# Wq's first half asked for on ScalarE's queue, 9 warm-up matmuls in place of 12, and a new written order of all engines, in a two-layer graph attention kernel on 8 cores

## The chip, the cores and the metric

The kernel runs on the 8 cores of one Trainium2 chip. Each core takes 2 of the 16 batches whole, and no core talks to another. The time is the device time of the slowest core in microseconds (us). The engines of a core are PE (TensorE, matrix products), DVE (VectorE), ACT (ScalarE), POOL (GpSimd) and SP (SyncE, which here only asks for transfers).

## The reference, cut to what matters

x is (16, 512, 256), adj is (16, 512, 512) of 0 and 1 (about 1 in 64 is a 1), all weights are 256 x 256.

```python
# layer 0: attention with 8 heads of 32, masked by adj
q, k, v = x @ Wq + bq, x @ Wk + bk, x @ Wv + bv
logits = where(adj > 0, q.k / sqrt(32), -1e9)        # 16 x 8 x 512 x 512
x = layernorm(x + relu((softmax(logits) @ v) @ Wo + bo))
# layer 1: additive graph attention, one head
h = x @ W.T;  e = leaky_relu((h @ a1) + (h @ a2).T, 0.2)
x = layernorm(x + elu(softmax(where(adj == 0, -1e9, e)) @ x))
```

## The kernel before

**Tiles.** A core has 2 batches of 512 rows, each cut into 4 row tiles of 128. A row tile and one half of the heads (4 of 8) make a unit, so there are 16 units and 64 score tiles of 128 x 512. A unit goes through these steps. PE writes the four score tiles of the unit into four PSUM banks (`scores`, L470; I call the 16 calls scores(0) to scores(15), and what PE does from one to the next a group). DVE adds the mask, scales, and takes the row maximum (`maximum`, L815). ACT takes the exponential and its row sum (`weights`, L642). PE turns each of the four 128 x 128 blocks of the result (`turn`, L482), ACT or DVE copies the turned tile out of PSUM (`take_turned`, L653 on ACT, L826 on DVE), and PE multiplies with v (`weigh`, L503; one call covers a pair of units and is cut into two halves, which have places of their own). The row sums are inverted by DVE (`invert`), widened by POOL (`widen`), turned by PE (`spread_scales`, L515) and applied by DVE (`normalise`, L844), after which PE projects with Wo (`project_out`, L525 and L529).

DVE then adds the residual (`residual`), takes mean and variance, POOL raises the variance to the power -1/2 (`power1`, L360), DVE normalises (`normalise1`, L879) and takes two sums a row (`columns`, L892), from which layer 1 is made: PE spreads one of the sums over all partitions (`spread_f2`, L573, once a batch), ACT makes the leaky scores (`leaky`, L702), DVE masks them (`score_graph`, L904), ACT takes exponentials (`weights_graph`, L711), PE turns them (`turn_graph`, L585), ACT copies (`take_graph`, L722), PE sums (`sum_graph`, L598), ACT makes both parts of elu (`elu_parts`, L733 and L734), and DVE adds, takes statistics and normalises (`elu`, `residual2`, `statistics2`, `variance2`, `deviation2`, `normalise2`, L920 to L957), with `power2` (L366) on POOL in between. SP stores each finished tile (`store`, L279), in the order of the tiles.

**What sets the order.** Nothing is scheduled by a tool when the kernel runs: each engine's program is a loop over places, and a table says which call stands at which place, such as `PE_TURN` for `turn` or `DVE_NORMAL2` for `normalise2`. Semaphores between the engines do the waiting. Scores(u+1) waits until DVE has taken all four maxima of unit u (L467). The other users of PSUM on PE (turned tiles, projections, scales, graph) go around a ring of three banks, in the order of the tables, and a use waits until the use three places back has been read (`open_bank`, L379). The exponentials go round 8 buffers, so a maximum waits for the turn eight tiles before (L813).

**The start.** SP asks for transfers in the order of its lines (L282 to L304): x turned (first half of its features), half of Wq, half of Wk, second half of x turned, and so on. ACT asks for two bias columns (L736, L737). PE first multiplies a tile of ones 12 times (L604, the warm-up), then makes the first halves of q and k as soon as their data are there (`project_first`, L396), with four tiny products that sort the bias columns between the two (`sort_bias`, L431).

```python
pe.wait_ge(ones_done, 1)
for _ in range(WARM_UPS):
    pe.matmul(o_bank[:, 0:P], ones[:], ones[:], start=True, stop=True)
project_first()
for m in range(PE_PLACES):
    keep_warm(m)
    scores(place_of(m, PE_SCORES))
```

Of the kernel before, what the change touches and what calls it, by code (L numbers as in the profile page):

```python
# [13 lines left out]
P = 128  # L14
# [29 lines left out]
PE_SUM = (127, 129, 132, 133, 136, 138, 140, 141)
ACT_PLACES = 155
ACT_EXP = (1, 2, 3, 5, 7, 9, 10, 13, 14, 15, 17, 19, 20, 21, 23, 25, 31, 33, 36, 38, 39, 42, 43, 44, 45, 46, 47, 50,
           51, 52, 53, 56, 57, 58, 59, 63, 65, 66, 68, 69, 72, 73, 76, 80, 81, 84, 85, 87, 89, 90, 91, 93, 97, 98,
           99, 101, 105, 110, 111, 114, 115, 116, 118, 120)
ACT_TAKE = (-1, 4, 6, 8, 11, 12, -1, 16, 18, 22, -1, 27, 28, 29, 30, 34, 35, -1, 40, -1, -1, 48, 49, -1, -1, -1, 54,
            -1, -1, 60, 61, -1, 64, 67, -1, -1, 70, 71, 74, 75, 78, 79, 82, 86, 88, 92, 95, 96, 100, -1, 102, 103,  # L50
            104, -1, -1, 112, 113, -1, -1, 117, 119, 121, -1, 125)
ACT_QK = (-1, 0, 37, 55)
ACT_SCALES = (32, 41, 62, 77, 94, 106, 123, 129)
ACT_FOLD = (24, 83)
ACT_BO = (26,)
# [9 lines left out]
DVE_MASK = (0, 6)  # L65
# [12 lines left out]
DVE_BO = (30,)  # L78
# [948 lines left out]
```

## Time and profile before

| what | value |
|---|---|
| median of 2 runs | 132.77 us (132.7 to 132.84) |
| the profiled execution | 132.32 us |
| its span, first to last instruction, slowest core | 130.3 us (cores: 129.5 to 130.3) |
| PE busy | 122.1 us, 94% of the span |
| DVE busy | 101.1 us, 78% |
| ACT busy | 97.9 us, 75% |
| POOL busy | 45.1 us, 35% |
| chain that ended last, on PE | 85% of the span |

The profile is of the slowest core (core 5 here); the trace has all eight. Matmuls are pipelined, so the duration of one is not the time that it takes from the engine; how far apart groups of them stand in the chain is. What stands in the span's 130.3 us and what in the 2.0 us around it (132.32 less 130.3) is kept apart below.

### The profile page before, as it was taken

What the parts mean: (1) busy time and instruction counts of PE and PEld (TensorE: products, weight loads), DVE (VectorE), ACT (ScalarE), POOL (GpSimd) and SP (SyncE); (2) the same over time, 40 slices, a digit from 0 to 9 for tenths busy, and PEclk for the clock granted to TensorE, in tenths of its full rate; (3) what the DMA queues carried; (4) which work ended last, traced back from release to release, by engine and by line L of the source; (5) the groups of instructions that cost most, each with busy time, mean ns of one, the idle gap of its engine ahead of it and who ended that gap; (6) DMA issues with size and microseconds to landing.
All of it is one profiled execution on the core that took longest, in us unless ns stands there. A gap on an engine that the chain in (4) does not pass through costs nothing.

```text
span 130.3 us, 2960 instructions; the slowest of 8 cores (129.5 to 130.3 us)
## 1 busy us (share of the span) xinstructions
PE 122.1 (94%) x959; PEld 81.8 (63%) x959; DVE 101.1 (78%) x327; ACT 97.9 (75%) x240; POOL 45.1 (35%) x57
## 2 busy tenths in 40 slices
PE   6999999999999999999999999999999999889910
PEld 6932466675645564658659684566876688668800
DVE  0003897996688696957979999999998788999982
ACT  4004687989997989649798994999999746998620
POOL 3004299320580000340039994870033021321331
PEclk9999999999999999999999999999999999999995
DMA  2788999820000000000000000000000000011213
GB/s 72 159 237 151 238 259 284 277 77 3 0 0 0 5 0 0 0 0 5 3 0 0 0 5 0 3 0 8 0 3 5 0 0 0 0 40 43 76 49 121
DMA packets 6619, 6.91 MB, mean 53 GB/s; under 512 B 1067, under 2 KB 5068, under 8 KB 6604
## 3 DMA queue, kind: packets, MB, share of 16 engines
q1 hardware_dynamic: 6316, 6.72, 18.8%
q8 instruction: 8, 0.13, 0.5%
q14 instruction: 7, 0.06, 0.1%
q10 hardware_dynamic: 288, 0.00, 0.1%
HBM read 5.67 MB, written 1.05 MB: 52 GB/s over the span
## 4 chain that ended last, share of the span: by engine, by line
PE 85%; DVE 4%; ACT 4%; issue 3%; POOL 1%; POOLq 1%; ACTq 0%; DVEq 0%
PE ring L482 23%; PE score_bank L470 13%; PE o_bank L503 12%; PE ring L598 7%; PE ring L392 6%; PE ring L427 5%; PE o_bank L604 4%; PE ring L529 4%; PE ring L453 4%; PE ring L515 2%; PE ring L585 2%; DVE probs L815 2%; ACT adj_in L702 1%; ACT adj_in L711 1%; POOL rstd L366 1%
## 5 line engine op out<-in xcount | busy, mean ns | idle before, releaser
L815 DVE CUSTOM_DVE_ANT_0 probs<-score_bank,mask_a 128x512 f32<-128x512 f32 x64 | 41.4, 685 | 9.5 <-issue 4.8
L642 ACT ACTIVATE probs<-probs,shift 128x512 f32<-128x512 f32 x64 | 45.8, 719 | 1.5 <-DVE shift L815 1.4
L482 PEld LDWEIGHTS ring<-ident,probs 128*128 128x128 f32 x256 | 28.6, 141 | 11.6 <-issue 8.7
L482 PE MATMUL ring<-ident,probs 128*128 128x128 f32 x256 | 34.3, 276 | 0.1
L653 ACT COPY pT<-ring 128x512 f32<-128x512 f32 x44 | 24.5, 583 | 5.1 <-PE ring L482 4.7
L470 PE MATMUL score_bank<-k_f,q_f 32*128 32x512 f32 x128 | 18.2, 640 | 0.1
L503 PE MATMUL o_bank<-pT,v 128*32 128x256 f32 x256 | 16.9, 385 | 0.0
L598 PE MATMUL ring<-rows,g_pT 128*128 128x256 f32 x64 | 15.1, 382 | 0.9 <-ACT g_p L734 0.6
L352 POOL TENSOR_SCALAR mask_g<-adj_in 128x512 bf16<-128x512 int32 x8 | 15.4, 1930 | 0.6
L330 POOL COPY rden_wide<-rden 128x128 f32<-128x128 f32 x16 | 4.4, 291 | 28.4 <-DVE rden L833 28.0
L826 DVE COPY pT<-ring 128x512 f32<-128x512 f32 x20 | 13.5, 683 | 0.9 <-PE ring L482 0.8
L598 PEld LDWEIGHTS ring<-rows,g_pT 128*128 128x128 f32 x64 | 11.7, 190 | 2.8 <-ACT g_p L734 0.8
L344 POOL TENSOR_SCALAR mask_a<-adj_in 128x512 bf16<-128x512 int32 x6 | 11.6, 1926 | 5.3 <-DMA adj_in<-in_adj 4.9
L360 POOL TENSOR_TENSOR rstd<-var,minus_half 128x1 f32<-128x1 f32 x8 | 5.1, 631 | 23.5 <-DVE var L872 23.4
L503 PEld LDWEIGHTS o_bank<-pT,v 128*32 128x32 f32 x256 | 6.8, 109 | 9.6 <-issue 5.1
L642 ACT ACTIVATION_READ_ACCUMULATOR probs<-probs,shift 128x1 f32 x64 | 12.3, 193 | 0.0
L366 POOL TENSOR_TENSOR rstd<-var,minus_half 128x1 f32<-128x1 f32 x8 | 5.3, 666 | 14.2 <-DVE var L950 14.2
L778 DVE TENSOR_SCALAR k_f<-ring,bias_f 128x512 f32<-128x512 f32 x2 | 1.5, 750 | 10.8 <-PE ring L392 10.5
L529 PE MATMUL ring<-wo,oT 128*128 128x256 f32 x32 | 8.3, 382 | 0.0
L470 PEld LDWEIGHTS score_bank<-k_f,q_f 32*128 32x128 f32 x128 | 5.0, 183 | 4.4 <-issue 4.0
L453 PE MATMUL ring<-wv,xT_in 128*128 128x256 f32 x32 | 7.6, 381 | 0.0
L892 DVE CUSTOM_DVE_ANT_0 f_junk<-rows,w 128x256 f32<-128x256 f32 x16 | 6.3, 430 | 0.5 <-DVE rows L879 0.4
(92 smaller groups left out, 160.7 us busy)
## 6 DMA issues: line engine op xcount, KB each, us to landing
adj_in<-in_adj SPq DMA_DIRECT2D x8, 256.0 KB, 8.3
xT_in<-in_xT SPq DMA_DIRECT2D x4, 256.0 KB, 7.5
rows<-in_x SPq DMA_DIRECT2D x2, 512.0 KB, 9.1
out_x<-g_p SPq DMA_DIRECT2D x4, 128.0 KB, 2.1
out_x<-adj_in SPq DMA_DIRECT2D x4, 128.0 KB, 1.8
wq<-in_Wq SPq DMA_DIRECT2D x2, 128.0 KB, 5.9
wk<-in_Wk SPq DMA_DIRECT2D x2, 128.0 KB, 4.9
wv<-in_Wv SPq DMA_DIRECT2D x1, 256.0 KB, 8.0
```

The costliest lines, as they stand in the source:

```text
L344: pool.tensor_scalar(mask_a[b][:, t, :], adj_in[b][:, t, :], 0.0, NEG, ALU.is_le, ALU.mult).then_inc(pool_masks, 1)
L352: pool.tensor_scalar(mask_g[b][:, t, :], adj_in[b][:, t, :], 0.0, NEG, ALU.is_equal, ALU.mult).then_inc(graph_masks, 1)
L453: mm = pe.matmul(dst, xT_in[b][:, c, (2 * i + t) * P:(2 * i + t + 1) * P], wv[:, c, :], start=(c == 0), stop=(c == FT - 1))
L470: pe.matmul(score_bank[j][:], q_f[b][g][mine, t * P:(t + 1) * P], k_f[b][g][mine, :], start=True, stop=True).then_inc(s_ready, 1)
L482: mm = pe.transpose(bank[:, t * P:(t + 1) * P], probs[n % PROB_BUFS][:, t * P:(t + 1) * P], ident[:])
L503: mm = pe.matmul(o_bank[HD * j:HD * (j + 1), :], v[b][:, t, h * HD:(h + 1) * HD], pT[w % 2][:, j, t, :], start=(t == 0), stop=(t == NT - 1))
L529: mm = pe.matmul(bank, oT[pair % 2][:, g, half * P:(half + 1) * P], wo[:, g, :], start=False, stop=(g == G - 1))
L598: mm = pe.matmul(bank[:, 0:D], g_pT[t % 2][:, m, :], rows[b][:, m, :], start=(m == 0), stop=(m == NT - 1))
L642: act.activation(masked, masked, ACT.Exp, scale=-1.0, bias=shift[:, n:n + 1], accum_out=den[:, u, j:j + 1]).then_inc(exp_done, 1)
L653: act.copy(pT[w % 2][:, j, :, half * P:(half + 1) * P], bank_of("turn", 0, n)[:].rearrange("p (t q) -> p t q", t=NT)).then_inc(act_took, 1)
L815: dve.tensor_tensor_reduce(probs[n % PROB_BUFS][:], score_bank[j][:], mask_a[b][:, t, :], -SCALE, BIG, ALU.add, ALU.min, shift[:, n:n + 1] ...
L826: dve.tensor_copy(pT[w % 2][:, j, :, half * P:(half + 1) * P], bank_of("turn", 0, n)[:].rearrange("p (t q) -> p t q", t=NT)).then_inc(dve_ ...
```

## The change

The transfer of Wq's first half is asked for by ACT, ahead of its two bias columns, and SP's list is one entry shorter. The products that sort the bias columns come one step later. There are 9 warm-up products. All tables of places are new.

```diff
-WARM_UPS = 12
+WARM_UPS = 9
...
-PE_SCORES = (1, 5, 10, 15, 21, 28, 34, 41, 49, 56, 66, 73, 80, 87, 95, 105)
+PE_SCORES = (1, 4, 11, 17, 24, 32, 38, 44, 50, 60, 66, 73, 82, 90, 97, 105)
...
-DVE_NORMAL2 = (174, 177, 184, 188, 189, 195, 196, 197)
+DVE_NORMAL2 = (177, 183, 186, 194, 196, 197, 198, 199)
...
             sp.dma_start(xT_in[0][:, 0, :], xT[0, 0:P, :]).then_inc(d_xT[0][0], 16)
-            sp.dma_start(wq[:, :, 0:P], Wq.rearrange(by_feature, p=P)[:, :, 0:P]).then_inc(d_wq[0], 16)
             sp.dma_start(wk[:, :, 0:P], Wk.rearrange(by_feature, p=P)[:, :, 0:P]).then_inc(d_wk[0], 16)
...
                         if c == FT - 1:
                             mm.then_inc(qk_ready, 1)
-                    if c == 0:
-                        sort_bias()
+                            if i == 0:
+                                sort_bias()
...
+            act.dma_start(wq[:, :, 0:P], Wq.rearrange("(c p) n -> p c n", p=P)[:, :, 0:P]).then_inc(d_wq[0], 16)
             act.dma_start(bias_in[:, 0, :], bq).then_inc(d_bias, 16)
             act.dma_start(bias_in[:, 1, :], bk).then_inc(d_bias, 16)
```

Three places show what the new tables do. The lines of the changed kernel are one or two lower than before (L470 is now L469, and so on).

PE from its start up to the third set of scores, before (`o_bank<-ones` is the warm-up, `wq` and `wk` with `xT_in` are the projections of the first batch, `ident,probs` are turned tiles):

```order
L604 MATMUL o_bank<-ones 128x128 x12
L392 MATMUL ring<-xT_in,wq 32x512 x4
L392 MATMUL ring<-xT_in,wk 32x512 x4
L436 MATMUL o_bank<-bias_in,ident 32x4 x4
L392 MATMUL ring<-xT_in,wq 32x512 x4
L392 MATMUL ring<-xT_in,wk 32x512 x12
L470 MATMUL score_bank<-k_f,q_f 128x512 x4
L392 MATMUL ring<-xT_in,wq 32x512 x8
L482 MATMUL ring<-ident,probs 128x128 x8
L470 MATMUL score_bank<-k_f,q_f 128x512 x4
L482 MATMUL ring<-ident,probs 128x128 x8
L453 MATMUL ring<-wv,xT_in 128x256 x4
```

and in the changed kernel:

```order
L603 MATMUL o_bank<-ones 128x128 x9
L391 MATMUL ring<-xT_in,wq 32x512 x4
L391 MATMUL ring<-xT_in,wk 32x512 x4
L391 MATMUL ring<-xT_in,wq 32x512 x4
L435 MATMUL o_bank<-bias_in,ident 32x4 x4
L391 MATMUL ring<-xT_in,wk 32x512 x12
L469 MATMUL score_bank<-k_f,q_f 128x512 x4
L452 MATMUL ring<-wv,xT_in 128x256 x8
L469 MATMUL score_bank<-k_f,q_f 128x512 x4
L391 MATMUL ring<-xT_in,wq 32x512 x8
L481 MATMUL ring<-ident,probs 128x128 x20
L469 MATMUL score_bank<-k_f,q_f 128x512 x4
```

The two projections of v for the first batch stand right behind the first scores now, ahead of the last piece of q and of every turned tile.

PE at its end, from the second batch's spread sums on, before (`ident,f_col` is `spread_f2`, `ident,g_p` and `ident,adj_in` are turned graph tiles of the first and second batch, `rows,g_pT` is `sum_graph`):

```order
L573 MATMUL score_bank<-ident,f_col 128x128 x4
L585 MATMUL ring<-ident,g_p 128x128 x4
L598 MATMUL ring<-rows,g_pT 128x256 x8
L585 MATMUL ring<-ident,adj_in 128x128 x8
L598 MATMUL ring<-rows,g_pT 128x256 x4
L585 MATMUL ring<-ident,adj_in 128x128 x4
L598 MATMUL ring<-rows,g_pT 128x256 x4
L585 MATMUL ring<-ident,adj_in 128x128 x4
L598 MATMUL ring<-rows,g_pT 128x256 x8
```

and in the changed kernel:

```order
L572 MATMUL score_bank<-ident,f_col 128x128 x4
L584 MATMUL ring<-ident,g_p 128x128 x4
L597 MATMUL ring<-rows,g_pT 128x256 x4
L584 MATMUL ring<-ident,adj_in 128x128 x4
L597 MATMUL ring<-rows,g_pT 128x256 x4
L584 MATMUL ring<-ident,adj_in 128x128 x4
L597 MATMUL ring<-rows,g_pT 128x256 x4
L584 MATMUL ring<-ident,adj_in 128x128 x4
L597 MATMUL ring<-rows,g_pT 128x256 x4
L584 MATMUL ring<-ident,adj_in 128x128 x4
L597 MATMUL ring<-rows,g_pT 128x256 x8
```

The first turned tile of the second batch now stands between the last two sums of the first batch, and the turned tiles and sums alternate from there.

DVE at its end, before (`L957` is `normalise2`: its four tiles of the first batch are called g_p, those of the second adj_in; `stats` and `mv` are the statistics):

```order
L937 BN_STATS stats<-adj_in 128x6
L944 BN_AGGR mv<-stats 128x2
L950 TENSOR_SCALAR var<-mv 128x1
L944 BN_AGGR mv<-stats 128x2
L950 TENSOR_SCALAR var<-mv 128x1
L920 SCALAR_TENSOR_TENSOR adj_in<-adj_in,rows 128x256
L930 SCALAR_TENSOR_TENSOR adj_in<-adj_in 128x256
L937 BN_STATS stats<-adj_in 128x6
L944 BN_AGGR mv<-stats 128x2
L950 TENSOR_SCALAR var<-mv 128x1
L957 TENSOR_SCALAR adj_in<-adj_in,mv,rstd 128x256 x3
```

and in the changed kernel:

```order
L937 BN_STATS stats<-adj_in 128x6
L944 BN_AGGR mv<-stats 128x2
L950 TENSOR_SCALAR var<-mv 128x1
L944 BN_AGGR mv<-stats 128x2
L950 TENSOR_SCALAR var<-mv 128x1
L920 SCALAR_TENSOR_TENSOR adj_in<-adj_in,rows 128x256
L930 SCALAR_TENSOR_TENSOR adj_in<-adj_in 128x256
L937 BN_STATS stats<-adj_in 128x6
L957 TENSOR_SCALAR g_p<-g_p,mv,rstd 128x256
L944 BN_AGGR mv<-stats 128x2
L950 TENSOR_SCALAR var<-mv 128x1
L957 TENSOR_SCALAR adj_in<-adj_in,mv,rstd 128x256 x4
```

Before, the last tile of the first batch and the first tile of the second were normalised further up, ahead of these rows. Now the one stands between the last tile's statistics and their aggregate and the other at the very end, so the stores of five tiles, where it was three, are released there.

## Rows read from the trace of the kernel before

**Rows 1.** Chain that ended last, core 5: start us, us, engine, output, line, matmul records.
```profile
1.05 4.88 PE o_bank L604 x24
5.93 1.96 PE ring L392 x14
...
11.46 1.07 PE score_bank L470 x8
...
20.14 1.07 PE score_bank L470 x8
...
22.24 1.73 PE ring L453 x8
...
56.24 1.00 PE o_bank L503 x16
...
57.61 0.87 PE ring L482 x8
...
89.00 1.07 PE score_bank L470 x8
...
109.21 0.45 PE score_bank L573 x4
...
121.93 0.02 issue
```

**Rows 2.** Timeline of PE, core 6: start us, us, engine, line, operation, out<-in, records.
```profile
1.05 5.49 PE L604 MATMUL o_bank<-ones 128*128 128x128 f32 x24 [1.05 <-POOL minus_half L314]
6.47 1.26 PE L392 MATMUL ring<-xT_in,wq 128*32 128x512 f32 x8
7.55 1.03 PE L392 MATMUL ring<-xT_in,wk 128*32 128x512 f32 x8
```

**Rows 3.** Timeline of PE and SP's queue in the first 7 us, core 5.
```profile
1.24 0.42 SPq L283 DMA_DIRECT2D wq<-in_Wq  x1
1.71 0.46 SPq L284 DMA_DIRECT2D wk<-in_Wk  x1
6.81 0.22 PEld L392 LDWEIGHTS ring<-xT_in,wk 128*32 128x32 f32 x8 [0.67 <-DMA wk<-in_Wk]
```

**Rows 4.** Line L290 on core 0: the load of Wv, issue and landing.
```profile
L290 SPq DMA_DIRECT2D wv<-in_Wv x1: 469/469/469, 4.2 to 4.2; - x1
...
DMA to landing us min/median/max: 9.3/9.3/9.3
```

**Rows 5.** Timeline of DVE, core 5: two maxima in a row, and a normalisation beside POOL.
```profile
13.30 0.69 DVE L815 CUSTOM_DVE_ANT_0 probs<-score_bank,mask_a 128x512 f32<-128x512 f32 x1
...
13.91 0.69 DVE L815 CUSTOM_DVE_ANT_0 probs<-score_bank,mask_a 128x512 f32<-128x512 f32 x1
...
67.24 0.81 DVE L879 TENSOR_SCALAR rows<-rows,mv,rstd 128x256 f32<-128x256 f32 x1 [0.69 <-POOL rstd L360]
```

**Rows 6.** Timeline of the graph layer's end, core 5.
```profile
109.68 1.85 ACT L702 ACTIVATE adj_in<-score_bank,f_col 128x512 f32<-128x512 f32 x3 [0.24 <-PE score_bank L573]
...
112.15 1.97 PE L598 MATMUL ring<-rows,g_pT 128*128 128x256 f32 x8 [0.34 <-ACT g_pT L722]
...
112.60 0.76 ACT L711 ACTIVATE adj_in<-adj_in,g_shift 128x512 f32<-128x512 f32 x1
...
115.57 1.96 PE L598 MATMUL ring<-rows,g_pT 128*128 128x256 f32 x8 [0.58 <-ACT g_p L734]
```

**Rows 7.** Timeline of the last 7 us, core 5.
```profile
125.23 0.43 DVE L937 BATCH_NORM_STATS2 stats<-adj_in 128x6 f32<-128x256 f32 x1
125.81 0.18 DVE L944 BATCH_NORM_AGGREGATE mv<-stats 128x2 f32<-128x6 f32 x1
...
126.09 1.26 DVE L957 TENSOR_SCALAR adj_in<-adj_in,mv,rstd 128x256 f32<-128x256 f32 x3
126.26 0.65 POOL L366 TENSOR_TENSOR rstd<-var,minus_half 128x1 f32<-128x1 f32 x1 [1.04 <-DVE var L950]
126.53 1.30 SPq L279 DMA_DIRECT2D out_x<-adj_in  x3
```

More of the change, by code:

```diff
@@ new lines @@
+PE_WEIGH = (31, 45, 61, 72, 89, 98, 115, 122)
+PE_WEIGH_REST = (33, 49, 65, 74, 91, 104, 119, 123)
+PE_SCALES = (30, 36, 62, 67, 83, 99, 106, 120)
+PE_OUT = (53, 56, 77, 79, 110, 113, 125, 126)
+PE_QK = (-1, -1, 0, 5, 14, 21, 27, 35)
+PE_V = (2, 3, 19, 41)
+PE_FOLD = (28, 58)
+PE_F2 = (107, 130)
+PE_TURN_GRAPH = (121, 124, 127, 131, 133, 135, 137, 139)
+PE_SUM = (128, 129, 132, 134, 136, 138, 140, 141)
+ACT_PLACES = 153
+ACT_EXP = (1, 2, 3, 4, 5, 6, 9, 10, 15, 17, 18, 20, 21, 22, 24, 26, 27, 30, 32, 34, 35, 37, 38, 39, 44, 45, 46, 47,
+           50, 51, 55, 58, 59, 60, 62, 63, 66, 67, 68, 71, 72, 74, 75, 77, 80, 82, 83, 85, 89, 91, 93, 95, 98, 99,
+           100, 102, 105, 106, 107, 108, 111, 114, 116, 117)
@@ new lines @@
+ACT_TAKE = (7, 8, -1, 11, 12, 13, 14, -1, 19, -1, 23, 25, -1, -1, -1, 31, -1, 41, 42, 43, -1, -1, 48, 49, 52, 53, 54,
+            56, 57, -1, -1, 64, -1, 70, 73, 76, -1, 78, 79, 81, 84, -1, 87, 88, 90, 92, 94, 96, 97, -1, 101, -1, 104,
+            -1, -1, -1, -1, 112, -1, 115, -1, 119, 120, 122)
+ACT_QK = (-1, 0, 16, 28)
+ACT_SCALES = (36, 40, 65, 69, 86, 103, 109, 125)
+ACT_FOLD = (29, 61)
+ACT_BO = (33,)
+ACT_F2 = (110,)
+ACT_EXP_GRAPH = (121, 124, 129, 130, 137, 140, 143, 147)
+ACT_TAKE_GRAPH = (127, 128, 131, 138, 141, 145, 148, 150)
@@ new lines @@
+ACT_ELU = (132, 133, 139, 144, 146, 149, 151, 152)
+ACT_LEAKY = (113, 118, 123, 126, 134, 135, 136, 142)
+DVE_PLACES = 200
+DVE_MAX = (1, 2, 3, 5, 9, 10, 12, 13, 15, 16, 17, 18, 20, 22, 23, 25, 31, 33, 34, 35, 36, 37, 39, 41, 43, 44, 46, 48,
+           53, 54, 56, 57, 59, 60, 61, 66, 72, 73, 74, 75, 81, 82, 83, 84, 88, 92, 94, 96, 103, 104, 105, 106, 111,
+           112, 113, 114, 120, 121, 123, 124, 129, 130, 132, 137)
+DVE_MASK = (0, 4)
+DVE_TAKE = (-1, -1, 14, -1, -1, -1, -1, 19, -1, 21, -1, -1, 29, 30, 32, -1, 40, -1, -1, -1, 50, 52, -1, -1, -1, -1,
+            -1, -1, -1, 68, 71, -1, 80, -1, -1, -1, 86, -1, -1, -1, -1, 99, -1, -1, -1, -1, -1, -1, -1, 115, -1, 119,
+            -1, 125, 126, 128, 131, -1, 135, -1, 138, -1, -1, -1)
@@ new lines @@
+DVE_QK = (-1, 11, 28, 42)
+DVE_V = (6, 7, 26, 51)
+DVE_INVERT = (8, 24, 27, 38, 45, 55, 64, 70, 79, 89, 93, 108, 116, 122, 134, 142)
+DVE_NORMALISE = (49, 58, 78, 90, 117, 127, 147, 153)
+DVE_RESIDUAL = (62, 67, 95, 97, 133, 140, 156, 159)
+DVE_STATISTICS = (63, 69, 98, 100, 136, 143, 157, 160)
+DVE_DEVIATION = (65, 76, 101, 102, 139, 146, 158, 162)
+DVE_NORMAL = (77, 85, 107, 109, 145, 150, 161, 164)
+DVE_COLUMNS = (87, 91, 110, 118, 148, 151, 163, 166)
+DVE_BO = (47,)
+DVE_SCORE_GRAPH = (141, 144, 154, 155, 170, 171, 172, 179)
@@ L84 @@
+DVE_INVERT_GRAPH = (149, 152, 165, 168, 174, 180, 181, 185)
+DVE_ADD = (167, 173, 175, 182, 184, 188, 190, 193)
+DVE_DEVIATION2 = (169, 176, 178, 187, 189, 191, 192, 195)
+DVE_NORMAL2 = (177, 183, 186, 194, 196, 197, 198, 199)
 POOL_PLACES = 46
[L85 to L88 removed]
+POOL_MASK = (2, 3, 5, 10, 11, 16)
+POOL_MASK_GRAPH = (0, 7, 17, 20, 22, 29, 31, 37)
```

62 lines of the change are left out of this document (6 added, 56 removed).

## The prediction

> **What bounds the kernel now.** I read the spans of the cores first (129.5 to 130.3 us, so no core stands out), then the chain of waits, then the timelines of its first 22, its last 22 and some middle microseconds, and last what each engine's order holds between two sets of scores.
>
> The chain is on PE for 85% of the span. From 5.93 on core 5 it runs through projections, scores(0) at 11.46, scores(2) at 20.14 and scores(15) at 89.00, up to the end of the last graph sum at 121.93 plus one more sum of 1.73, about 123.6 [rows 1]. What is behind that, 6.7 us up to 130.3, is elu, statistics and stores. So the time is a start of about 6 us, PE's work, its waits, and a tail.
>
> PE's work is the same before and after, since no product is added or dropped behind the warm-ups. I price it by how far apart groups stand in the chain [rows 1]: four scores 1.07, one turned tile 0.87/2 = 0.44, half of a weighing 1.00, a graph sum or half of v 1.73 (one turned graph tile as one turned tile; a projection of the second batch as half of v; scales 0.27, from the same pace; an output projection 0.98). With that, scores(0) to scores(15) hold 74.5 us of work before, and took 89.00 - 11.46 = 77.5. The 3.0 of difference are 0.9 in the first two groups (8.68 us for 7.8: two sets of scores 2.14, one piece of q 1.74, five turned tiles 2.2, half of v 1.73) and some 2.1 in the other thirteen, 0.16 each, which reads as PE's own pace rather than as waits. From scores(15) to the second spread sums (chain time 109.21) 20.2 us hold 19.5 with the keep-warm products, and from there to PE's end 14.4 hold 13.0. So PE waits for some 0.9 + 0.7 + 1.4 = 3.0 us in all: the new order can't give back more than that and what the start holds.
>
> **Start: -0.7 us.** On core 6 the 24 records of the 12 warm-ups take 5.49 us, 0.229 each, and PE goes over to Wq at once at 6.5 [rows 2]. Nine warm-ups are 18 records, 4.1 us, and end near 5.2: 1.35 earlier. Whether data are there then decides. On core 5 the Wk half was asked for at 1.71 and PE waited for it until 6.81, while Wq, asked for at 1.24, was there before [rows 3]. With Wq on ACT's queue, Wk is SP's second transfer and is asked for at 1.24, 0.47 earlier, so it lands near 6.3. Hence -0.5 on core 5 and at most -1.35 on core 6; I take -0.7, nearer to the row with the wait. The two bias columns move one issue back on ACT (some 0.45 us, the distance of SP's issues [rows 3]); the products that need them move one step back too, and this costs nothing unless they come after the second projection of q. All of SP's later transfers come 0.47 earlier.
>
> One load counts against it. v now stands right behind scores(0) and needs Wv, which on core 0 was asked for at 4.2 and landed 9.3 later, at 13.5 [rows 4]. Asked for 0.47 earlier it lands at 13.0; scores(0) near 10.8 there ends at 11.9, so that core would wait 1.1 us. It was not the slowest, which is why this takes the term only from its better end to -0.7.
>
> The bounds are -1.35 and +0.6: if PE runs at the pace of the warm-ups through the first two half projections (1.96 us at core 5's pace [rows 1], so 3.9), they end at 5.2 + 3.9 = 9.1 in place of 6.5 + 2.0 = 8.5 on core 6.
>
> Of the clock the page's slices show a granted 0.9 or more of 2.4 GHz from the start; that PE is slower early shows in the spacing alone. The first eight records of Wq on core 6 still take 1.26 us against 1.03 for the next eight [rows 2], while core 5's 24 warm-up records took 4.88 in all [rows 1]: the same program got faster at different times on two cores. The Trainium skill (TensorE: Matmul & The Clock Gate, Part 1: The HAM clock gate) says that a free-running monitor releases a throttle, so that the point of the change is not set by how many products one issues. The trace agrees that it varies. By that rule core 6 would do most of Wq's products at half pace, 1.8 in place of 0.9 us, and gain about 0.5 of the 1.35; by the count of warm-ups alone it would gain all of it.
>
> **The new order up to the second spread sums: +0.2 us.** In the first two groups the work is 9.5 us now (two halves of v in place of one), in which the maxima of eight tiles have more time. I put the waits at 0.5 in place of 0.9, so -0.4; between 0 and 0.9 all is possible.
>
> In the middle I compared DVE's work with PE's, group by group. Two maxima in a row stand 0.61 apart [rows 5]; I count a copy, a graph score and a v like one (0.61), the smaller ones 0.1 to 0.4, the pair of column sums 0.7. Before, groups 6 to 14 hold 49.7 us of PE work and 44.8 of DVE work. Now it is 43.5 and 42.1, because the projections of the second batch went into earlier groups. Group 10, for instance, has scores 1.07, scales 0.27, four turned tiles 1.76 and half a weighing 1.00 on PE, 4.1 in all, and four maxima 2.46, a normalisation 0.34, a copy 0.61 and the column sums 0.70 on DVE, also 4.1. As long as the four maxima come first in a group (2.46 of 4.1) PE doesn't wait for DVE. ACT has gained room in the same counts. I put +0.3 for the groups in which PE must wait for a copy or a scale; it can be -0.3, and its far end is the second rival's.
>
> Behind scores(15) half a weighing (1.00) less is left to do and one spread (0.44) more, which cancels against what was pulled ahead. The second half of DVE's list there has two graph scores ahead of the normalisation that the seventh weighing waits for; with a turned tile that waits for a bank I put +0.3 (0 to 1).
>
> **The end of the graph layer: -0.4 us.** Before, PE waited 0.34 and 0.58 us for ACT's copies before the last sum of the first batch and the first of the second [rows 6]: 0.9. Now a turned tile of the second batch stands between the two last sums of the first, so one sum (1.73) lies beside the copy that the next one needs. But that turned tile has its own wait. ACT starts three leaky tiles 0.02 us after the spread sums' chain end (109.66) and is at it for 1.85 us, then comes the exponential of 0.76 [rows 1, 6]: 112.3, and the read of its sum behind it, 112.5. PE has a turned tile and a sum, 2.17 us, and is there at 111.8. So 0.9 goes and 0.5 to 0.7 comes back, some of it shared; with the copies in better order behind it I take -0.4, between -0.9 and +0.6.
>
> **The tail: +0.6 us.** Before, DVE's last three normalisations start at 126.09 and take 1.26; the last one waits for POOL's 126.26 + 0.65 = 126.91. SP asks for the three stores in 1.30 us, 0.43 each, from 126.53 to 127.83 [rows 7]. Now one normalisation (0.4) stands between the last statistics (end 125.66) and their aggregate (125.81), of which the gap hides 0.15: +0.25. Then four follow, and SP has four stores to ask for from 126.53 + 0.25 on: 126.78 + 4 x 0.43 = 128.5 against 127.83, +0.7. If the fifth and the fourth are out of the way early, it is 0. I take +0.6 (0 to 0.9).
>
> **Sum.** -0.7 + 0.2 - 0.4 + 0.6 = -0.3 us on the profiled execution's 132.32, so 132.0 us; the median of the runs shown stands 0.45 above that execution, so **132.5 us** against 132.77.
>
> **Rivals.**
> *Faster: the start in full and no new wait.* -1.35 at the start, -0.7 in the first groups, -0.9 in the graph layer, nothing at the tail: -2.95, 129.8 us. For it: PE is gapless in the middle now, so an order of the same kind may be, too. Against it: the wait for Wk on core 5, the load of Wv on core 0, and the five stores.
>
> *Slower: DVE becomes the bound in groups 6 to 14.* Its 42.1 us hold only if operations overlap as two maxima do (0.69 long, 0.61 apart [rows 5]) and if POOL doesn't slow them; a normalisation beside a POOL mask took 0.81 us [rows 5], against 0.4 for one of the same shape in the tail. At 0.77 a maximum (0.69 and 0.08 for the read of its result), 36 maxima cost 5.6 more: 47.7 against 43.5, and scores(u+1) then waits for the fourth maximum in most groups. Price +4.2, 136.7 us. It decides once DVE's work in these groups is over PE's 43.5. Against it: such maxima run 0.61 apart in the trace wherever the scores are there.
>
> *Slower clock.* PE pauses between 5.2 and 6.3 for Wk, and the faster pace only comes behind the four half projections: 5.53 us of them at core 5 [rows 1] take 11, which less the 1.35 is +4.2 at worst and some +2 if half of it is hit: 134.5. Against it: on core 5 PE waited 0.67 us on the weights' side [rows 3] and kept its pace.
>
> *The change of queue does nothing.* Wk and the second half of x turned land when they did, if the bytes ahead of them set it and not when they are asked for: the start gives 0, the sum is +0.4, 133.2 us. Against it: Wq, asked for 0.47 before Wk, was there before it [rows 3].
>
> **How the numbers follow.** Forecast 0.68, the start without gain 0.08, slower clock 0.07, DVE bound 0.08, faster 0.09. The range is 130.6 to 134.9: it leaves out the DVE case and most of the faster one. The likeliest case's own range is 131.4 to 133.8. Two per cent are 2.66 us, about what a measurement of this kernel can tell from no change; so faster means under 130.1 (half of the faster case, 0.05), slower over 135.4 (the DVE case and a little of the clock's, 0.09), and 0.86 is left.
>
> **What would show it.** Right: the first Wq product near 5.2 and scores(0) 0.5 to 1 us earlier on the slowest core; scores(15) at about the same distance from scores(0), within 1 us; less than 14.4 us from the second spread sums to PE's end; SP's last issue 0.5 us or more later behind the last sum. Wrong: a gap on PE ahead of scores in groups 6 to 14 with DVE's maximum as its releaser, DVE without idle time there, a Wq product spaced as the warm-ups are beyond 8 us, or a PE that starts at 6.5 as before.

## The result, and the profile after

The changed kernel took 134.11 us (median of all executions), the kernel before 132.91 us on the same chips; the ratio without the executions in which cores ran at a lower clock is 1.0074, 95% interval 1.0054 to 1.0095. That is 1 us slower. By 2% it counts as no change; it is inside the range of the prediction, and on the other side of no change than the -0.3 us forecast. In the later sets of runs part of the cores, or all of them for some microseconds, often ran at a granted clock of 0.81 or 0.82, which moves every time there by more than the change does. So beside the medians I give the mean span of the cores whose mean granted clock was over 0.978 ("cores at full clock"), with an interval over executions.

The profiled execution of the changed kernel took 133.01 us, with a span of 131.0 us on its slowest core, core 3 (cores: 130.1 to 131.0). I cut every core's span at the same four points, read from its timeline of PE, and took means over the eight cores:

| stretch, mean of 8 cores, us | before | after | least on a core, before | least, after |
|---|---|---|---|---|
| start to scores(0) | 11.69 | 11.17 | 11.19 | 10.72 |
| scores(0) to scores(1) | 4.30 | 5.49 | 4.25 | 4.73 |
| scores(1) to scores(2) | 4.33 | 5.36 | 4.27 | 5.36 |
| scores(2) to scores(15) | 68.84 | 67.72 | 68.82 | 67.71 |
| scores(15) to PE's end | 34.70 | 33.84 | 34.70 | 33.82 |
| PE's end to the span's end | 6.21 | 7.05 | 6.02 | 6.54 |

From scores(1) on, the cores agree to 0.04 us up to PE's end in all stretches but the first of before (4.27 to 4.43). So a stretch's least value can be read as its time without the waits that differ from core to core; waits that all cores share are still in it (0.9 us in the graph layer of either kernel, see below). From scores(0) to PE's end that is 4.25 + 4.27 + 68.82 + 34.70 = 112.04 before and 4.73 + 5.36 + 67.71 + 33.82 = 111.62 after. PE's new order is 0.42 us shorter by itself. What it meets on the way is not.

The chain of waits on core 3 (start us, us, what), to be held against [rows 1]:

```profile
4.68 11.01 DMA adj_in<-in_adj
...
15.72 0.04 DVE mask_a L764
...
16.06 0.68 DVE probs L815
...
16.81 1.14 PE score_bank L469 x8
17.95 1.88 PE ring L391 x16
...
22.24 1.07 PE score_bank L469 x8
...
89.95 1.07 PE score_bank L469 x8
...
109.47 0.45 PE score_bank L572 x4
...
122.00 0.02 issue
```

Before, the chain was on PE from 1.05 on. Now its part up to 16.8 us is a transfer, a mask row and a row maximum. The same place on PE and on DVE, in the timelines of core 3 (start us, us, engine, line, operation, out<-in, idle before and its releaser):

```profile
10.72 1.14 PE L469 MATMUL score_bank<-k_f,q_f 32*128 32x512 f32 x8
11.84 3.69 PE L452 MATMUL ring<-wv,xT_in 128*128 128x256 f32 x16
16.81 1.14 PE L469 MATMUL score_bank<-k_f,q_f 32*128 32x512 f32 x8 [1.28 <-DVE shift L815]
```

```profile
13.24 0.69 DVE L815 CUSTOM_DVE_ANT_0 probs<-score_bank,mask_a 128x512 f32<-128x512 f32 x1
...
15.72 0.43 DVE L764 TENSOR_SCALAR mask_a<-adj_in 128x512 bf16<-128x512 int32 x1 [1.78 <-DMA adj_in<-in_adj]
16.06 0.68 DVE L815 CUSTOM_DVE_ANT_0 probs<-score_bank,mask_a 128x512 f32<-128x512 f32 x1
```

DVE took three maxima of unit 0, then stood 1.78 us before its second mask row (`DVE_MASK`'s second place, 4), which needs adj's second tile, and only then took the fourth maximum (`DVE_MAX`'s fourth place, 5). That maximum's scores were there from 11.9 on and it needs only the first mask row; the engine's order held it. Scores(1) waits for all four. The tile was asked for at 4.68 and landed 11.0 us later; line L292 on core 3:

```profile
  DVE mask_a L764: 1.8, 1
...
DMA to landing us min/median/max: 11.0/11.2/11.3
```

The Trainium skill (TensorE: Matmul & The Clock Gate, Architectural detail: the array is 16× 32×32, not 1× 128×128) says that ACT's and DVE's queues are strictly first in, first out. The rows agree: a maximum that had all it needed stood 1.78 us behind a mask row that had not.

Against the least of 4.73, scores(1) came late by 1.23, 0.69, 0.23, 1.36, 1.13, 1.07, 0.39 and 0 us on cores 0 to 7, 0.76 in the mean; before, the waits of the first two groups were 4.30 + 4.33 - 8.52 = 0.11. Of core 0's 1.23 us, 0.27 came ahead of the products with Wv, which landed at 12.33 there; that is the load which the prediction counted against its start.

At the start the first product of Wq now comes at 5.2, as forecast for nine warm-ups, but on core 2 it meets what [rows 2] shows only in part:

```profile
5.19 1.94 PE L391 MATMUL ring<-xT_in,wq 128*32 128x512 f32 x8
6.90 1.14 PE L391 MATMUL ring<-xT_in,wk 128*32 128x512 f32 x8
```

On three other cores (0, 4 and 7) PE now waits 0.22 to 0.49 us for the second half of x turned, where before one core waited 0.14. On core 4:

```profile
7.07 1.10 PE L391 MATMUL ring<-xT_in,wq 128*32 128x512 f32 x8 [0.49 <-DMA xT_in<-in_xT]
```

At the end PE's wait before the second batch's first graph sum is one of 0.91 us, where [rows 6] had 0.34 and 0.58; and the last microseconds on DVE, POOL and SP's queue of core 3 answer to [rows 7]:

```profile
112.98 0.63 PE L584 MATMUL ring<-ident,adj_in 128*128 128x128 f32 x4 [0.91 <-ACT adj_in L710]
```

```profile
125.31 0.43 DVE L937 BATCH_NORM_STATS2 stats<-adj_in 128x6 f32<-128x256 f32 x1
125.65 0.40 DVE L957 TENSOR_SCALAR g_p<-g_p,mv,rstd 128x256 f32<-128x256 f32 x1
125.96 0.18 DVE L944 BATCH_NORM_AGGREGATE mv<-stats 128x2 f32<-128x6 f32 x1
...
126.24 1.37 DVE L957 TENSOR_SCALAR adj_in<-adj_in,mv,rstd 128x256 f32<-128x256 f32 x4
126.41 0.65 POOL L365 TENSOR_TENSOR rstd<-var,minus_half 128x1 f32<-128x1 f32 x1 [1.12 <-DVE var L950]
126.67 1.79 SPq L279 DMA_DIRECT2D out_x<-adj_in  x4
```

Five normalisations stand where three stood, the last issue of a store ends at 126.67 + 1.79 = 128.46, and with PE's end at 123.71 (before: 127.83 and 123.64) that is 0.56 us later behind PE. It is the same on every core (4.75 us behind PE's end, 4.18 to 4.20 before). The other part of the tail's 0.84 lies behind that issue and differs between cores: 7.05 - 4.75 = 2.30 us in the mean, 2.02 before.

### The profile page after: what moved, and what is told of

Read it like the earlier page. It is cut to its first block, busy times and chain, and to the rows that moved or that the text cites. A ratio compares the mean times of both kernels' runs of the same rounds, so it can differ in the third digit from the quotient of the medians.

```text
span 131.0 us, 2948 instructions; the slowest of 8 cores (130.1 to 131.0 us)
## 1 busy us (share of the span) xinstructions
PE 120.4 (92%) x953; PEld 80.3 (61%) x953; DVE 102.6 (78%) x329; ACT 97.5 (74%) x238; POOL 46.0 (35%) x57
## 3 DMA queue, kind: packets, MB, share of 16 engines
HBM read 5.67 MB, written 1.05 MB: 51 GB/s over the span
## 4 chain that ended last, share of the span: by engine, by line
PE 84%; DMA 4%; DVE 4%; issue 2%; ACT 2%; SPq 1%; DVEq 0%; ACTq 0%
PE ring L481 23%; PE score_bank L469 13%; PE o_bank L502 12%; PE ring L597 8%; PE ring L452 5%; PE ring L528 5%; PE ring L426 5%; PE ring L391 4%; DMA xT_in<-in_xT 4%; PE ring L584 3%; PE ring L514 2%; ACT adj_in L701 1%; PE ring L524 1%; DVE adj_in L957 1%; DVE adj_in L930 1%
## 5 line engine op out<-in xcount | busy, mean ns | idle before, releaser
L481 PE MATMUL ring<-ident,probs 128*128 128x128 f32 x256 | 33.7, 277 | 0.0
L652 ACT COPY pT<-ring 128x512 f32<-128x512 f32 x42 | 23.4, 584 | 5.6 <-PE ring L481 5.0
L469 PE MATMUL score_bank<-k_f,q_f 32*128 32x512 f32 x128 | 18.2, 639 | 1.0 <-DVE shift L815 0.9
L329 POOL COPY rden_wide<-rden 128x128 f32<-128x128 f32 x16 | 5.0, 318 | 39.4 <-DVE rden L833 39.4
L826 DVE COPY pT<-ring 128x512 f32<-128x512 f32 x22 | 15.0, 684 | 1.8 <-PE ring L481 1.7
L469 PEld LDWEIGHTS score_bank<-k_f,q_f 32*128 32x128 f32 x128 | 5.0, 183 | 6.2 <-issue 3.8
```

The lines of the kernel that those rows point to most:

```text
L469: pe.matmul(score_bank[j][:], q_f[b][g][mine, t * P:(t + 1) * P], k_f[b][g][mine, :], start=True, stop=True).then_inc(s_ready, 1)
L481: mm = pe.transpose(bank[:, t * P:(t + 1) * P], probs[n % PROB_BUFS][:, t * P:(t + 1) * P], ident[:])
L652: act.copy(pT[w % 2][:, j, :, half * P:(half + 1) * P], bank_of("turn", 0, n)[:].rearrange("p (t q) -> p t q", t=NT)).then_inc(act_took, 1)
L826: dve.tensor_copy(pT[w % 2][:, j, :, half * P:(half + 1) * P], bank_of("turn", 0, n)[:].rearrange("p (t q) -> p t q", t=NT)).then_inc(dve_ ...
```

## The experiments

The theory: the start saves what it saves, and the second mask row's place on DVE (with the landing of adj's second tile) and the list of last normalisations give it back. The rival: the loss lies spread over the new order of all engines. Each of the four experiments is a set of runs on one chip, with the kernel before among them.

**One: the two places mended, and the start alone.** The first edit puts the second mask row behind the fourth maximum, in the changed kernel:

```diff
-DVE_MAX = (1, 2, 3, 5, 9, ...
-DVE_MASK = (0, 4)
+DVE_MAX = (1, 2, 3, 4, 9, ...
+DVE_MASK = (0, 5)
```

The second takes two of the last normalisations ahead (the y2 rows of the expectations), in the changed kernel:

```diff
-DVE_ADD = (167, 173, 175, 182, 184, 188, 190, 193)
-DVE_DEVIATION2 = (169, 176, 178, 187, 189, 191, 192, 195)
-DVE_NORMAL2 = (177, 183, 186, 194, 196, 197, 198, 199)
+DVE_ADD = (167, 173, 175, 182, 184, 188, 191, 195)
+DVE_DEVIATION2 = (169, 176, 178, 187, 190, 193, 194, 196)
+DVE_NORMAL2 = (177, 183, 186, 189, 192, 197, 198, 199)
```

The third has the new start in the kernel before, with its tables as they were:

```diff
-WARM_UPS = 12
+WARM_UPS = 9
-            sp.dma_start(wq[:, :, 0:P], ...).then_inc(d_wq[0], 16)
+            act.dma_start(wq[:, :, 0:P], ...).then_inc(d_wq[0], 16)
-                    if c == 0:
-                        sort_bias()
+                            if i == 0:
+                                sort_bias()
```

The mask row alone:

> The changed kernel with one exchange on DVE: the second mask row of the first batch comes behind the fourth maximum, as in the kernel before, instead of ahead of it. Theory 1 (the second scores wait for that maximum, which stands behind a mask whose adj tile lands only at some 15.5 us): scores(1) starts 4.6 to 4.8 us behind scores(0) on all cores in place of 4.7 to 6.0, PE's wait of 1.3 us for DVE ahead of scores(1) is gone, and the time falls by 0.6 to 1.2 us against the changed kernel, to a ratio of 0.998 to 1.003 of before. Theory 2 (the two halves of v, whose Wv lands late, hold scores(1) back): scores(1) stays where it is, ratio 1.006 to 1.009. Theory 3 (the tail of five stores makes the loss): ratio unchanged too.

The y2 rows alone:

> The changed kernel with the last tile of the first batch and the first tile of the second normalised further up, behind the sixth and the seventh elu, so that three normalisations and three stores are left at the end as before. Theory 3 (five stores at the end cost 0.6 us): the span behind PE's last graph sum falls from some 7.2 to 6.6 us and the ratio by 0.004 to 0.006, to some 1.002. Theory 1 (nearly all of the loss is the wait ahead of scores(1)): ratio 1.005 to 1.009, as the changed kernel.

Both:

> Both edits of the changed kernel: second mask row behind the fourth maximum, and three normalisations at the end. If the wait ahead of scores(1) and the five stores are two separate costs of some 1.0 and 0.6 us, they add up and the ratio is 0.993 to 0.998, faster than before. If one of them was hidden by something else, it is not under that of the better single edit.

The start alone:

> The kernel before with the new start alone: Wq's first half asked for on ScalarE's queue ahead of the bias columns, 9 warm-ups, the bias products one step later; all orders as before. Theory S (the start gives what scores(0) gains, some 0.5 us, and the old order passes it on): ratio 0.994 to 0.998. Rival (the adj tile for the second mask, needed at the same place in DVE's order but earlier in time, takes it back): scores(0) is 0.5 us earlier, scores(2) is not, ratio 0.998 to 1.001.

Measured: 135.10, 134.75 and 134.82 us for the three, 133.91 for the start alone, 134.81 for the kernel before. The start alone is 0.993 of it, as a plain quotient of medians without an interval; the mended kernels are level with it, and the two edits don't add up as expected. The granted clock shows why this set of runs can't tell. Windows of PE on core 0 of the kernel with the mask row mended (from:to, us, busy (records), granted clock, DMA share, GB/s):

```profile
10.00:12.00 2.00, 2.00 (x20) 1.00 1.05 371
...
14.00:16.00 2.00, 2.00 (x9) 0.81 0.97 239
16.00:18.00 2.00, 2.00 (x13) 0.81 0.99 309
...
28.00:30.00 2.00, 2.00 (x18) 1.00 0.01 4
```

At 0.81 the 16 products with Wv take 4.5 us in place of 3.7 on that core. The 0.8 us more is about the wait that the edit removes (0.76 in the mean of the cores). The tail can still be compared, since the granted clock was back at 1.00 long before it: PE's end to the span's end took 6.77 and 6.72 us in the mean with the y2 rows taken ahead, 7.11 without.

**Two: the mask's wait by itself.** The changed kernel unaltered, the mask row mended again, and two new edits. One puts the mask row ahead in the kernel before; its expectation counts the maxima from nought, it is between the third and the fourth:

```diff
-DVE_MAX = (1, 2, 3, 4, 8, ...
-DVE_MASK = (0, 6)
-DVE_QK = (-1, 5, 44, 63)
+DVE_MAX = (1, 2, 3, 5, 8, ...
+DVE_MASK = (0, 4)
+DVE_QK = (-1, 6, 44, 63)
```

The other leaves the changed kernel's orders and asks for adj's second tile earlier:

```diff
+            sp.dma_start(wv[:], ...).then_inc(d_wv, 16)
+            sp.dma_start(adj_in[0][:, 1, :], adj[0, P:2 * P, :]).then_inc(d_adj[0][1], 16)
             sp.dma_start(wq[:, :, P:D], ...).then_inc(d_wq[1], 16)
-            sp.dma_start(wv[:], ...).then_inc(d_wv, 16)
             sp.dma_start(bv_all[:], ...).then_inc(d_bv, 16)
-            for t in range(1, NT):
+            for t in range(2, NT):
```

The control:

> The changed kernel unaltered, as the control beside the other three of this call. On record so far it stood at 1.007 of the kernel before. Both theories (the wait of VectorE's second mask row in the first two groups; the longer tail behind the graph layer) expect 1.004 to 1.010 again where the granted clock stays at 1.00 between 12 and 28 us. If the clock is granted at 0.81 there, as in the profiles of the first four experiments, the matmuls of groups 1 to 3 are longer by about 2 us in both kernels, the wait of 1.28 us ahead of scores(1) is hidden beside them, and the ratio should come out at 1.000 to 1.004.

The mask row ahead in the kernel before:

> The kernel before with one edit: its second mask row on VectorE is moved from behind the fourth row maximum to between the second and the third. The theory of the mask (the row waits there for tile 1 of adj, which lands 10 to 12 us after its issue on most cores) expects scores(1) later by 0.5 to 1.0 us and a time 0.4 to 1.0 us over the kernel before (1.003 to 1.008). The rival, that the order of the other engines costs the time and the mask row waits where PE has work enough, expects 1.000 within 0.2%.

Adj's second tile asked for earlier:

> The changed kernel with its orders kept and one edit on SyncE: tile 1 of adj is asked for behind Wv and ahead of Wq's second half and bv (issue some 0.5 us earlier, and ahead of 256 KB of other transfers). The theory of the mask expects the mask row at 13.5 to 15 us in place of 15.7, scores(1) 0.8 to 1.5 us earlier, and 0.6 to 1.2 us off the changed kernel (0.991 to 0.996 of it). The rival that the wait is only exchanged for the next one (the 16 matmuls with Wv, of which Wv now lands no later, or bv, which lands later and holds the two copies of v) expects less than 0.3 us off.

The mask row mended again:

> The changed kernel with its second mask row behind the fourth row maximum, now beside the changed kernel on one chip. The theory of the mask expects the wait of 1.28 us ahead of scores(1) gone on PE where the clock is granted at 1.00, and 0.5 to 1.2 us off the changed kernel; where the clock is granted at 0.81, less than 0.4 us off, since the 16 matmuls with Wv then last until the maxima are done anyway. The rival (the next wait, for the first row of exponentials and the turns behind scores(1), ends at the same time) expects less than 0.3 us off in either case.

The medians of all four and of the kernel before lie at 152.2 to 152.8 us, since in most executions some cores ran at 0.81 from 9 to 12 us on to the end. Ratios: 1.0055 (1.0011 to 1.0099) for the changed kernel, 1.0027 (1.0000 to 1.0054) for the mask row ahead, 1.0030 (0.9999 to 1.0062) for the earlier tile; for the mended mask row two executions ran at full clock on every core (132.35 and 133.11), which no median of this set can be held against. On cores at full clock, against the kernel before's 130.14 us:

| kernel | span less before's, us | scores(0) to scores(1), least to most |
|---|---|---|
| changed | +0.31 (0.11 to 0.50) | 4.72 to 5.30 |
| before, mask row ahead | +0.38 (0.13 to 0.59) | 4.25 to 4.80 |
| changed, adj's tile earlier | -0.03 (-0.20 to 0.13) | 4.72 to 4.91 |
| changed, mask row mended | +0.11 (-0.09 to 0.30) | 4.72 to 4.73 |

The mask row alone costs the kernel before what the whole change costs in this set. Its wait is there, on core 5 (timelines of DVE and PE):

```profile
14.67 0.43 DVE L764 TENSOR_SCALAR mask_a<-adj_in 128x512 bf16<-128x512 int32 x1 [0.49 <-DMA adj_in<-in_adj]
...
15.76 1.14 PE L470 MATMUL score_bank<-k_f,q_f 32*128 32x512 f32 x8 [0.47 <-DVE shift L815]
```

And it goes where the row stands behind the maximum. Core 0 of the mended kernel, PE and then DVE: the row still waits 0.99 us for the tile, but scores(1) follow the products with Wv at once.

```profile
12.14 3.72 PE L452 MATMUL ring<-wv,xT_in 128*128 128x256 f32 x16
15.79 1.14 PE L469 MATMUL score_bank<-k_f,q_f 32*128 32x512 f32 x8
...
15.89 0.43 DVE L764 TENSOR_SCALAR mask_a<-adj_in 128x512 bf16<-128x512 int32 x1 [0.99 <-DMA adj_in<-in_adj]
```

With the tile asked for earlier the row runs at 14.28 on core 0 without a wait, and both copies of v behind it had bv in time. None of the cores at full clock in this execution waited for bv, so the rival that only the next wait comes up is not borne out here:

```profile
14.28 0.61 DVE L765 TENSOR_SCALAR mask_a<-adj_in 128x512 bf16<-128x512 int32 x1
14.81 0.68 DVE L816 CUSTOM_DVE_ANT_0 probs<-score_bank,mask_a 128x512 f32<-128x512 f32 x1
...
15.42 1.28 DVE L790 TENSOR_TENSOR v<-ring,bv_all 128x512 f32<-128x512 f32 x2
```

The sizes are half of what I expected (0.6 to 1.2 us off the changed kernel): 0.35 us (0.16 to 0.53) for the earlier tile, 0.20 us (-0.01 to 0.41) for the mended row. The interval of the mended row takes in zero. The wait itself is smaller in this set, 0 to 0.58 us on the cores of the control.

**Three: the start, the sum of the mends, and twelve warm-ups.** The start alone and both mends again; all three mends together; the changed kernel with `WARM_UPS = 12`.

The start alone:

> The kernel before with the start of the changed one alone (9 warm-ups, Wq's first half on ScalarE's queue, SyncE begins with x, the bias columns turned behind the first head's matmuls), all other orders as they were. The fourth experiment put it at 0.993 of the kernel before with a clock of 0.81 in groups 1 to 3. The theory (the start saves what it was meant to, the new order spends it again) expects 0.992 to 0.997 once more, on cores at full clock 0.4 to 1.0 us shorter spans. The rival, that the first result came of the clock of that call, expects 0.998 to 1.002.

Both mends:

> The changed kernel with its second mask row behind the fourth row maximum and with two of the last y2 rows on VectorE taken ahead, as the kernel before has them. The theory that these two places hold the loss expects 0.5 to 0.7 us less than the changed kernel on cores at full clock: -0.2 to -0.4 us against the kernel before, a ratio of 0.996 to 0.999. The rival, that the loss lies spread in the new order of the stages between (the graph layer's start, the turns of PE), expects 1.002 to 1.006.

All three:

> As the kernel beside it, and tile 1 of adj is asked for ahead of Wq's second half and bv. The theory expects scores(1) 4.72 us behind scores(0) on every core at full clock, and little over the kernel beside it: 0 to 0.2 us less. The rival, that asking for adj first makes the two copies of v wait for bv, expects 0.1 to 0.4 us more than the kernel beside it.

Twelve warm-ups:

> The changed kernel with 12 warm-up matmuls on PE in place of 9. If the warm-ups still set the start (PE waits for no transfer behind them), scores(0) comes 0.6 to 0.8 us later; where the second mask row's transfer sets scores(1), part of that is returned there and the time is 0.1 to 0.5 us over the changed kernel. If the transfers of x, Wq and Wk set the start, nothing changes within 0.2 us. On cores at full clock the span is compared with 130.45 us of the changed kernel (130.14 of the kernel before, the reference of each call).

Medians 152.22, 152.15, 151.99 and 153.03 us beside 152.50; ratios 0.9962 (0.9942 to 0.9983) for the start alone and 1.0038 (1.0021 to 1.0055) for twelve warm-ups. On cores at full clock against 130.15: start alone -0.34 (-0.57 to -0.10), both mends -0.14 (-0.33 to 0.09), all three -0.25 (-0.45 to -0.03), twelve warm-ups +0.88 (0.62 to 1.06). So the start is worth 0.3 to 0.6 us, seen from either kernel (0.88 less the changed kernel's 0.31 in the other set); the mends take the changed kernel from +0.31 to the kernel before or a little under it. With all three mends scores(1) stand 4.72 to 4.73 us behind scores(0) on every core at full clock. But here the rival shows on one core: on core 7 the copies of v waited 1.19 us for bv, and scores(2) came 6.00 us behind scores(1) in place of 5.36:

```profile
17.10 1.29 DVE L790 TENSOR_TENSOR v<-ring,bv_all 128x512 f32<-128x512 f32 x2 [1.19 <-DMA bv_all<-in_bv]
```

PE's end to the span's end is 6.85 us with both mends against 7.04 in the control (means of cores at full clock). That is a quarter of what the tail lost. DVE's last normalisations are three again, on core 6 of the kernel with both mends, but SP's last issue ends at 123.21 + 4.02 = 127.23, 4.69 us behind PE's end at 122.54 (4.75 in the changed kernel, 4.19 before):

```profile
123.21 4.02 SPq L279 DMA_DIRECT2D out_x<-adj_in  x4
...
124.62 0.43 DVE L937 BATCH_NORM_STATS2 stats<-adj_in 128x6 f32<-128x256 f32 x1
...
125.48 1.26 DVE L957 TENSOR_SCALAR adj_in<-adj_in,mv,rstd 128x256 f32<-128x256 f32 x3
```

The edit did not put the old end back. The normalisations that it took ahead stand in front of the last tile's sums on DVE. DVE works without a pause there, and the last statistics now start 2.08 us behind PE's end, where it was 1.59 before and 1.60 in the changed kernel. What three normalisations save at the end is spent 0.5 us earlier, so no run here has the old tail in the new order.

**Four: side by side.** The last set has the changed kernel, the start alone, the changed kernel with all three mends, and the start alone with adj's second tile asked for earlier (the edit on SP shown above).

The changed kernel:

> The changed kernel unaltered, beside the three mended ones. Expected 1.003 to 1.008 of the kernel before, on cores at full clock 0.2 to 0.5 us over it (0.31 us in the call before).

The start alone:

> The kernel before with the start of the changed one alone. Expected 0.993 to 0.998 of the kernel before and 0.5 to 0.9 us under the changed kernel; on cores at full clock 0.2 to 0.5 us under the kernel before.

All three mends:

> The changed kernel with the mask row behind the fourth maximum, the two y2 rows taken ahead, and tile 1 of adj asked for ahead of Wq's second half and bv. If the order of the middle costs nothing, it equals the start alone within 0.1 us on cores at full clock; if that order costs, it lies 0.1 to 0.4 us over it. In either case it lies 0.3 to 0.7 us under the changed kernel.

The start and the earlier tile:

> The kernel before with the start alone and, besides, tile 1 of adj asked for ahead of Wq's second half and bv. In the old order the second mask row stands behind the fourth maximum and waited for that tile on few cores (0.15 and 0.54 us on two of eight), so 0 to 0.15 us less than the start alone is expected. The rival, that Wq's second half then lands too late for the second head group or bv for v, expects 0.1 to 0.5 us more.

Medians 135.41, 134.09, 134.85 and 133.84 us beside 134.65; ratios 1.0062 (1.0007 to 1.0117), 0.9961 (0.9912 to 1.0009), 1.0020 (0.9963 to 1.0076) and 0.9897 (0.9835 to 0.9959). On cores at full clock the start alone is 0.55 us under the kernel before (0.41 to 0.68) and with the earlier tile 0.42 (0.29 to 0.54): no gain from the tile there. Some of the 0.55 may be the clock's. In the second and third set the cores stand at either some 0.99 or some 0.82, and the bound of 0.978 parts them; here, as in the first set, it also lets in cores with a few microseconds at 0.81, such as core 1 of the start alone, 0.984 in the mean, with windows at 0.87 and 0.91 below. The last kernel's ratio comes of the clock: 78 of its 96 core spans were at full clock, 48 of 112 of the start alone, 121 of 280 of the kernel before, but only 9 of 96 of the changed kernel and 7 of 96 of the mended one. So the question that this set was to settle stays open: too few cores of the two kernels with the new order ran at full clock to tell 0.1 us (their differences have intervals from -0.65 to +0.78 and from -0.19 to +0.71). Windows of PE on core 5 of the changed kernel, and on core 1 of the start alone:

```profile
12.00:16.00 4.00, 3.25 (x19) 1.00 0.96 289
16.00:20.00 4.00, 4.00 (x28) 0.88 0.92 294
20.00:24.00 4.00, 4.00 (x29) 0.81 0.96 287
...
28.00:32.00 4.00, 4.00 (x22) 0.81 0.01 2
32.00:40.00 8.00, 8.00 (x47) 0.99 0.01 3
```

```profile
12.00:16.00 4.00, 4.00 (x32) 0.87 0.95 276
16.00:20.00 4.00, 4.00 (x28) 0.91 0.99 340
20.00:24.00 4.00, 4.00 (x32) 1.00 0.51 159
```

The best version is the kernel before with the new start alone: 0.993, 0.9962 and 0.9961 of it in three sets, under both kernels each time. The first has no interval, and that of the third (0.9912 to 1.0009) takes in 1. With adj's second tile asked for earlier it was 0.9897, measured once.

## Why the prediction was wrong

- **Start, -0.7 us.** Right in kind, somewhat too large: -0.52 in the profiled executions, -0.34 and -0.55 when alone. One execution is a coarse measure here: over the 15 traces with nine warm-ups the mean start to scores(0) goes from 10.81 to 11.61 us, 11.28 in their mean, and the two with the old start have 11.69 and 11.70. PE goes over at 5.2 and not 6.5, and part of the 1.35 goes into the first products of Wq, 1.94 us for eight records on core 2 against 1.17 on core 3, and part into waits for x, which the prediction did not price. Its reading of core 5 was off: the first products of Wk followed those of Wq after 0.89 us, as the same pieces do further on, so the 0.67 us of [rows 3] was hidden. Three warm-ups less are worth 0.57 with the new queue in place (0.88 less 0.31, from two sets). That does not make the change of queue nothing. Its rival's condition fails: Wk's first half landed at 5.55 in place of 6.20 in the mean of the cores, x's second half at 6.79 in place of 7.55. With twelve warm-ups PE waited for neither, and scores(0) came 11.60 us in, against 11.69 before; what the queue is worth with nine, no run shows, as none has nine with the old queue. The Trainium skill (DMA: Bandwidth & Descriptors, Issuing engines are not separate DMA queues) says that issuing from several engines saves no more than the issue itself; Wk was asked for 0.47 earlier and landed 0.65 earlier, so the gain is of that size, if somewhat above it in this one execution.
- **The first two groups, -0.4 us: the step that failed.** The prediction put the waits there at 0.5 in place of 0.9, saying that the maxima have more time. Measured are 0.76 in place of 0.11 in the mean, 1.36 on the slowest core. Two things went wrong. The 0.9 before was for the most part not waiting, but PE's own pace (the least over the cores is 8.52 us for what I had priced at 7.8, and on six of the eight cores PE has one gap of 0.08 us there). And the maxima have more time, but a mask row was put among them that waits for a transfer; the sum counted DVE's work and not what each instruction waits for. I had the trace of all eight cores and read core 5. There adj's tiles landed 7.4 to 7.7 us after their issue, on the six cores beside core 1 10.1 to 11.3. By the prediction's own prices the two groups hold 9.5 us of work and were to take 10.0; they took 10.85 in the mean and 11.45 on core 3. The mask row's place and the wait are shown as a cause by three runs: put in, the row costs the kernel before 0.38 us; put back, or its tile asked for earlier, 0.20 (-0.01 to 0.41) and 0.35 us come off. That is on the chip of the second set, where the change as a whole cost 0.31; for the 1.0 us of the first result the row's share is read from the trace alone.
- **The middle and the part behind scores(15), +0.6, and the graph layer's end, -0.4 us.** Together forecast at +0.2. By the least values PE from scores(0) to its end is 0.42 shorter, with the two first groups' pace in it, and no new wait shows up from scores(2) to scores(15): 67.72 on every core, and PE's longest gap there is 0.12 us. The waits that I priced at +0.3 twice did not come. The graph layer gave about -0.2 and not -0.4 (14.60 us from the second spread sums to PE's end before, 14.41 after, both on core 5), and not for the reason given: PE waits 0.91 at one place where it waited 0.34 and 0.58 at two.
- **The tail, +0.6 us.** Right in kind and in size: SP's last issue came 0.56 later behind PE on every core. The whole tail grew by 0.84 in the mean of the cores and by 0.6 on the slowest ones, the rest of it behind that issue. Taking two y2 rows ahead returned 0.2 to 0.4 of the whole, but only 0.06 of the 0.56, as it put work ahead of the last statistics.
- **The sum.** Means of the eight cores: -0.52 at the start, +0.66 waits in the first groups, -0.42 of PE's order, +0.84 at the tail make +0.56, and the spans differ by 130.62 - 130.07 = 0.55. The forecast had -0.7, -0.4, +0.2 and +0.6. Of the 0.86 between -0.3 and +0.56 the first groups make +1.06, the start +0.18, the tail +0.24, and PE's order, which went better than forecast, -0.62.
- **From spans to the time.** The time differs by 1.0 us and the mean core by 0.3 to 0.55. In 23 executions of the changed kernel with every core's mean clock over 0.97 the slowest core stood 0.90 us above the mean core (131.48 and 130.58; the three longest of 26 are left out). A wait that differs from core to core by 0 to 1.4 us is paid at its largest. For the kernel before there is one such execution in the profile, 0.23 us above its mean, so this last step is argued and not shown. The start alone with the earlier tile has a spread of this size too, 1.05 us in eight executions with every core's mean clock over 0.97 (131.41 and 130.36), though there some of it may be stretches at 0.81.
- **The rivals.** DVE bound in groups 6 to 14: no, 67.72 us in which PE once waits 0.12 us for DVE's maximum and nowhere longer. The full start: no. The slower clock as I meant it, a pause that keeps the early pace: eight records on some cores, not half a start.

## What to carry to other kernels

Ahead of moving an instruction earlier on an engine with a fixed order, ask what it waits for on every core and what stands behind it: a mask row of 0.43 us held a maximum that was ready, and through it PE, for up to 1.3 us. Transfers issued early, beside others, landed several microseconds apart on different cores here (adj's second tile of the kernel before 7.4 to 11.3 us after its issue); read the landing on all of them, and price the slowest. When a written order is replaced whole, cutting the span at points that both kernels have (here the sets of scores) and taking the least over the cores parts the order's own pace from the waits that differ from core to core. A mend that puts instructions back has to be read the same way: two normalisations taken ahead shortened the end of DVE's list and made what stands in front of it longer by nearly as much.

## What the runs showed of the hardware

- A transfer of 256 KB (one of adj's tiles 1 to 3), asked for at 4.7 to 6.4 us behind some 1.6 MB of others, took 10.6 to 12.2 us on seven cores and 9.1 to 10.2 on core 7; in the kernel before 6.8 to 7.9 us on two cores and 10.1 to 11.3 on six. Which cores are early differs between executions.
- The granted clock has a step at 0.81. On the cores that took it, it came between 12 and 18 us and lasted some 4 to 16 us in the first and fourth set, and in the second and third from 9 to 12 us on to the end (150 in place of 130 us). The Trainium skill (TensorE: Matmul & The Clock Gate, Seeing it yourself) names a peak-current limiter whose step is 13/16 of the full clock, 0.8125, for a whole die. The step agrees, but here it took pairs of cores and not a whole die, and the measurement decides: in one execution cores 0, 1 and 4 to 7 had spans of 130 to 131 us at 0.98 and more, and cores 2 and 3, of the first die, 150.8 and 150.1 at 0.82.
- Kernels with the new order were found with fewer cores over 0.978 on the chips of the first and fourth set: 9 and 7 of 96 core spans, against 121 of 280 and 48 of 112 with the old order (78 of 96 with the earlier tile); in the first set 6, 10 and 7 of 48, against 43 of 88 and 26 of 56. On the chip of the second set it was the other way round, 46 of 112 for the changed kernel and 82 of 280 for the kernel before. The cause was not tried.
